# Both feed-forward halves between the two kinds of scores in a slot with one step of attention, and values behind the second scores

## The edit

In a slot with one step, the second half of the feed-forward's product is issued directly behind the first, ahead of the step's first scores, where it was issued behind them. In every slot the values of a step, where it has some, are issued behind its second scores and not ahead of them. Only TensorE's order changes; the other engines' orders, the banks and all waits stay.

```diff
-            def step(n, c, s, i, half):
+            def step(n, c, s, i, half, alone):
+                if i is not None and quad2(i):
+                    scores_T(c, i)
                 if i is not None and values_at(i):
                     values(c, *values_at(i))
-                if i is not None and quad2(i):
-                    scores_T(c, i)
                 if n < NB:
                     feed_forward(n, s, half)
+                    if alone:
+                        feed_forward(n, s, 1)
                 if i is None:
                     return
                 if rows_at(i) is not None:
...
-                    for half in range(2):
-                        step(n, c, s, steps[half] if half < len(steps) else None, half)
+                    for half in range(1 if len(steps) == 1 else 2):
+                        step(n, c, s, steps[half] if half < len(steps) else None, half, len(steps) == 1)
```

## The computation

```python
x = x + layernorm(L0_attn(layernorm(x)))        # linear attention with decay, 16 heads of 128
x = x + layernorm(L0_ffn(layernorm(x)))         # h = silu(x Wg) * (x Wu); h Wd; inner width 2048
x = x + layernorm(L1_attn(layernorm(x)))        # 32 heads of 16, 8 key heads, causal:
#   scores = q @ k.T / sqrt(16) + mask; attn = softmax(scores); y = attn @ v; y @ wo.T
x = x + layernorm(L1_ffn(layernorm(x)))         # one row per sequence through an MLP, broadcast, gated
```

## The kernel as it stood

| | |
|---|---|
| median of three runs | 3866.43 us |
| span of the profiled execution | 3868.6 us |
| TensorE (PE) busy | 3565.9 us, 92% |
| VectorE (DVE) busy | 2526.1 us, 65% |
| ScalarE (ACT) busy | 1491.5 us, 39% |
| GpSimd (POOL) busy | 1501.4 us, 39% |
| TensorE idle before L2148 (first scores) | 26.2 us, of it 24.9 for the maxima of L1607 |
| TensorE idle before L2162 (second scores) | 17.6 us, of it 17.5 for exp, L1207 |
| TensorE idle before the down products in ps_Y | 14.9 us, of it 9.3 for hT_lo, 3.2 and 2.5 for y_acc |

### Profiler output for the unedited kernel

One profiled execution on the slowest core, in us unless ns is written; L12 is line 12 of the kernel. 1 busy time (PEld: TensorE's weight loads), 2 busy tenths in 40 slices (PEclk: granted clock), 3 DMA queues, 4 the chain that ended last, 5 costly groups with the idle time before them and its releaser, 6 DMA issues.

```text
span 3868.6 us, 50938 instructions
## 1 busy us (share of the span) xinstructions
PE 3565.9 (92%) x18408; PEld 2639.9 (68%) x18408; DVE 2526.1 (65%) x4046; ACT 1491.5 (39%) x2317; POOL 1501.4 (39%) x1834
## 2 busy tenths in 40 slices
PE   7878999999999999999999999999999999988674
PEld 5756786687767876687767876687767886664321
DVE  6755677567765776567664776567764776466348
ACT  5523433434252434434242534434242434316113
POOL 3421462246323552246323552245323652232128
PEclk9989999999999999999999999999999999987789
DMA  6567533355324534354334534354335533333304
GB/s 250 181 222 271 196 135 137 104 204 171 131 99 159 196 120 144 105 213 154 131 105 172 188 108 148 114 213 143 131 105 182 183 123 122 121 102 108 120 22 153
DMA packets 173797, 578.98 MB, mean 150 GB/s; under 512 B 14727, under 2 KB 14983, under 8 KB 168174
## 3 DMA queue, kind: packets, MB, share of 16 engines
q1 hardware_dynamic: 169854, 568.38, 41.3%
q10 hardware_dynamic: 3696, 7.34, 0.5%
HBM read 490.21 MB, written 84.93 MB: 149 GB/s over the span
## 4 chain that ended last, share of the span: by engine, by line
PE 58%; DVE 21%; issue 8%; POOL 7%; ACT 3%; DMA 3%; SPq 0%; DVEq 0%; ACTq 0%; POOLq 0%
PE ps_P L1942 21%; PE ps_Y L1942 9%; PE ps_E L1942 6%; PE ps_O L1942 4%; PE ps_O L2179 4%; PE ps_T L2148 3%; PE ps_E L2162 3%; PE ps_T L1942 2%; DVE roped L1401 2%; DVE pf L1463 2%; DVE stats L1367 1%; DVE ps_T L1600 1%; DVE roped L1395 1%; DVE row_max L1607 1%; POOL X L867 1%
## 5 line engine op out<-in xcount | busy, mean ns | idle before, releaser
L1942 PE MATMUL ps_P<-XnT_hi,w_ring 128*128 128x512 f32 x3328 | 1073.5, 404 | 41.0 <-DVE hf L1627 12.3
L1942 PEld LDWEIGHTS ps_P<-XnT_hi,w_ring 128*128 128x128 f32 x3328 | 602.0, 190 | 210.2 <-issue 73.5
L1942 PE MATMUL ps_P<-XnT_lo,w_ring 128*128 128x512 f32 x1664 | 655.1, 394 | 0.0
L984 POOL TENSOR_TENSOR hT_lo<-hf,hT_hi 128x512 fp32r<-128x512 f32 x128 | 164.8, 1288 | 874.8 <-ACT hT_hi L1055 874.8
L1207 ACT ACTIVATE probs<-ps_E 128x1024 f32<-128x1024 f32 x320 | 328.2, 1026 | 375.6 <-PE ps_E L2162 375.1
L874 POOL TENSOR_TENSOR pT_lo<-pf,pT_hi 128x512 fp32r<-128x512 f32 x256 | 346.3, 1365 | 302.7 <-ACT pT_hi L1055 302.7
L1607 DVE TENSOR_REDUCE row_max<-ps_T 128x4 fp32r<-128x1024 f32 x420 | 375.0, 916 | 10.3
L1942 PEld LDWEIGHTS ps_P<-XnT_lo,w_ring 128*128 128x128 f32 x1664 | 315.2, 189 | 69.9
L1600 DVE TENSOR_TENSOR ps_T<-ps_T,mask 128x512 f32<-128x512 f32 x300 | 176.2, 587 | 280.6 <-PE ps_T L2148 279.3
L1942 PE MATMUL ps_Y<-w_big,hT_hi 128*128 128x512 f32 x848 | 312.8, 414 | 14.9 <-POOL hT_lo L984 9.3
L885 POOL TENSOR_TENSOR sines<-swapped,sinT 128x512 f32<-128x512 f32 x160 | 224.8, 1405 | 171.6 <-ACT swapped L1055 165.4
(11 more groups left out here) (320 smaller groups left out, 7342.5 us busy)
## 6 DMA issues: line engine op xcount, KB each, us to landing
w_ring<-split_dram SPq DMA_DIRECT2D x412, 512.0 KB, 3.5
w_big<-split_dram SPq DMA_DIRECT2D x64, 2048.0 KB, 7.7
dec<-decay SPq DMA_DIRECT2D x32, 1024.0 KB, 5.0
split_dram<-w_ring SPq DMA_DIRECT2D x58, 512.0 KB, 4.2
split_dram<-w_big SPq DMA_DIRECT2D x36, 512.0 KB, 4.8
wo1w<-split_dram SPq DMA_DIRECT2D x8, 2048.0 KB, 7.6
gatew<-split_dram SPq DMA_DIRECT2D x7, 2048.0 KB, 11.9
X<-raw_f SPq DMA_DIRECT2D x46, 256.0 KB, 4.5
```

Of the source, the lines that this page charges most:

```text
L984: pool.tensor_tensor(hT[1][:, m % IC, :], hf[:, m % 2, :], hT[0][:, m % IC, :].bitcast(F32), ALU.subtract).then_inc(*h_lo.hit(n, m))
L1942: last = pe.matmul(dst, stat[s_], mov[m_], start=first_ and k == 0, stop=last_ and k == n - 1, **kw)
```

## Measured

The edit cost 0.6% of the run time.

The changed kernel takes 3891.54 us (median of four runs, 3884.62 to 3892.2) against 3868.08 us for the kernel before in the same set: ratio 1.006, 95% interval 1.0047 to 1.0072. It is slower by 23 us.

What follows compares the result with a forecast made beforehand. Where the change acts, the prediction took TensorE to bound the kernel, with VectorE free on average but not everywhere. 3866 + 21 + 20 - 8 = 3899 us, taken as 3895 because waits may overlap; range 3872 to 3913.

Steps and rivals of the forecast that it cites:

- the first and the third term: Waits for the late sum in bank Y0 at slot 10, +21 us; edges saved by joining the feed-forward's halves, -8 us.
- the second: At slot 7, before the down-products: TensorE waits for the late chain through VectorE, ScalarE and GpSimd, +20 us.
- late sums in bank Y0, slot 10: Sum lands 2.93 us after first scores, TensorE returns after 1.65; 3.0 us a batch, 21 in seven.
- late chain to hT_lo, slot 7: Chain ends 5.03 us after the scores, TensorE needs it after about 4.7; 3.0 us a batch, 20 in all.
- saved edges, seven rounds: Lone-step slots: one change of matmul kind goes, 0.1 to 0.3 us each; 5 to 15 us in all, say 8.
- The strongest way to the other side: If maxima aren't VectorE's last work before the sum: waits shrink, edges save 15 us, about 3855 us; chance of faster 0.08.

## Review

### Why the time rose, and where the prediction was right and wrong

The main cause: in a slot with one attention step the first scores now come later against the feed-forward, while VectorE still handles their mask and maxima ahead of the feed-forward's finished product, and TensorE needs what VectorE makes of that product soon. The numbers that show it: with VectorE alone told to take the product first in the two kinds of slot where this matters, the changed kernel went from 3891.5 to 3844.2 us, faster than the kernel before; with the joined halves alone the kernel took 3898.7 us against 3867.4 for the kernel before in that set, and with the values' move alone 3864.7.

The time forecast was 3895 us with a range of 3872 to 3913, and slower by over 0.2% at 0.84; 3891.5 was measured. The direction and the main mechanism, TensorE waiting for what VectorE gives behind the maxima, were right. That the sum came out near is in good part luck: the first and the third term missed in opposite directions, and the second is near in total but not made up as forecast.

| term, us | predicted | measured |
|---|---|---|
| late sums in bank Y0, slot 10 | +21 | +30.4 (22.7 of them new y_acc waits) |
| late chain to hT_lo, slot 7 | +20 | +17.3 |
| saved edges, seven rounds | -8 | -32.3 (5.5 of it waits, see below) |
| last round and tail | 0 | +8.6 |
| up to the first scores (same program) | 0 | -2.0 |
| sum | +33, taken as +29 | +22 |

Slots are counted in quarters of 12, four to a round: slot 7 makes the last up product, slots 8 to 11 the down products, through one bank, Y0. The measured terms are differences of stretches in the traces. Seven rounds take 2858.9 us before, 2874.3 after, 2843.9 with VectorE taking the product first in slot 10 alone, and 2826.6 with that in slots 7 and 10; last round and tail take 403.1 us before and 411.7 after. The edges are 2826.6 less 2858.9. Terms measured like this are good to some 3 us, by the scatter of the same program in those rounds (2870.8 to 2874.3).

The measured terms are not quite those of the forecast, which priced new waits. The kernel before waits there too, 3.2 us for y_acc behind slot 10 and 2.3 us for hT_lo behind slot 7, and with VectorE taking the product first these 5.5 us are gone as well. They are in the +30.4 and +17.3, and with the other sign in the -32.3. For the edges alone there are two better readings: TensorE's busy time in the seven rounds fell from 2774.0 to 2744.1 us, by 29.9, between the kernel before and the one with the product first in both slots; and the changes of tiling (explained below) fell from 937 to 797, which at 0.2 us each is 28 us.

- **The wait at slot 10 was right.** It was forecast that the sum lands 2.93 us after the first scores and that TensorE comes back after about 1.65 and waits about 1.4 (these two numbers themselves give 1.3). The trace after has 2.92 us, TensorE back after 1.52, and a wait of 1.46. In the first quarter, with no values between, the copy's waits grew from 3.2 to 15.7 us over seven rounds, 1.8 each, against 1.6 forecast. What the forecast had at nothing is TensorE's clock: behind this longest wait, 2.25 us, the granted clock fell to 0.50 in three of the seven rounds, which cost 4.2 us.
- **The chain at slot 7 was right in length (5.03 us forecast, 5.02 measured), but not where and how TensorE waits.** The chain goes from the first scores through VectorE's maxima and its inner result hf, ScalarE's hT_hi and GpSimd's hT_lo to the down products. The forecast had TensorE waiting for hT_lo about 1.5 us more in the first quarter, about 0.5 in one between and about 1.0 in the last. In the first quarter the wait is there (1.18 us in the trace after). In the second, ScalarE first turns the late hf into hT_hi and only then does its exp, and TensorE meets that exp first: 1.09 us of wait there, none at hT_lo, and a slot that is 1.3 us longer. In the third and the last quarter nothing is lost. The 40 steps of first scores end in slot 28 of 48, so the lone steps from slot 31 on have no maxima that could hold up a result. In seven rounds the hT_lo waits grew by 6.0 us and those for exp by 7.6.
- **The step that failed is the size of the saved edges**, taken as 8 us (5 to 15), where 27 to 30 were measured. The prediction counted one change of kind of matmul that goes, worth 0.1 to 0.3 us, at about eight lone steps a batch. What costs is a change of the array's tiling, and the scores of both kinds share theirs (64 x 128), while the values have 128 x 32 and the rest 128 x 128. Around a lone step that has both scores and values, from the first scores ahead of it to the feed-forward of the next slot, there were eight such changes; with the halves joined alone seven, with the values moved alone seven, with both five. Measured from each start of first scores to the same of the kernel before, with the round's first taken off and the median over seven rounds, such a step saved 0.2 us with the join alone, 0.2 with the values alone, and about 0.6 (0.55 to 0.63) with both: 0.2 us for each change of tiling. There are six such steps in a round, 25 us in seven. The two parts of the change are worth more together than apart: over the seven rounds 56 changes of tiling go with the join alone, 42 with the values alone and 140 with both. The Trainium skill, "TensorEngine Tiling (Array Packing)", section "Key Properties", says that changing the tiling mode drains TensorE; these numbers agree in that each change costs time, but don't show what the time goes into.
- **A step was missing: the last round**, which has attention and no feed-forward. There nothing fills the time between attention steps, and towards its end exp follows exp. The values behind the second scores put themselves between one exp and the next: with the values put ahead again in that round alone, the kernel took 3880.9 us where the changed one beside it took 3891.0, and the stretch from the last round's first scores to the end 404.9 us against 411.5. With the join alone that stretch was 403.0 us, as in the kernel before (403.1); with the values' move alone 410.2.
- **The strongest way to the other side was well chosen.** The forecast named VectorE's order as what decides: were the maxima not ahead of the sum, the time would be about 3855 us. With the product taken first in slots 7 and 10 it was 3844.2, lower because the edges had been undersized.

What stays open is how much of the last round's loss is TensorE's lower granted clock there (0.74 against 0.77 before). And no run puts the product first in the kernel before; what that would gain is bounded only by its trace, where the waits at these places are 5.5 us.

### What to carry to other kernels

When work is moved on the bottleneck engine, follow every other engine's fixed order against the new one: here a finished product lay in its bank for 2.6 us while VectorE waited for scores and worked on them, and moving that product ahead on VectorE turned a loss of 23 us into a gain of 23. Group matmuls of the same tiling next to each other, counting changes of tiling rather than changes of kind. And look at the rounds that lack one of the two interleaved streams: an order that costs nothing where the other stream fills in can lie on the chain there. A wait on the bottleneck engine can also cost more than its length, where the clock falls behind it.

### What the runs showed of the hardware

Each change of tiling, that is between 128 x 128, 64 x 128 and 128 x 32 matmuls, cost about 0.2 us of TensorE's time at a granted clock of 1.00. It shows on both sides of a change. In the kernel before, first scores of two matmuls take 0.43 us from their start to the next matmul's when a 128 x 128 one follows, and in the kernel after 0.33 us when second scores of the same tiling follow:

```profile
2030.05 0.50 PE L2148 MATMUL ps_T<-KT,QT 64*128 64x512 f32 x2
2030.38 0.40 PE L2162 MATMUL ps_E<-QT,KT 64*128 64x512 f32 x2
...
2030.71 0.86 PE L2179 MATMUL ps_O<-probs,V 128*32 128x256 f32 x16
```

The other half is the first 128 x 512 matmul behind another tiling: in the kernel after it is 0.34 us ahead of the next, where its successors follow each other every 0.23 to 0.24 us:

```profile
1993.24 0.50 PE L1942 MATMUL ps_Y<-w_big,hT_hi 128*128 128x512 f32 x1
1993.58 0.40 PE L1942 MATMUL ps_Y<-w_big,hT_lo 128*128 128x512 f32 x1
1993.82 0.62 PE L1942 MATMUL ps_Y<-w_big,hT_hi 128*128 128x512 f32 x2
```

A change of kind without a change of tiling costs nothing that shows. In the kernel before, transposes (128 x 128) start 0.23 us behind the last matmul of a down product, the same distance as inside the product:

```profile
2000.72 0.39 PE L1942 MATMUL ps_Y<-w_big,hT_hi 128*128 128x512 f32 x1
2000.95 0.60 PE L2134 MATMUL ps_P<-ident_dec,k_pack 128*128 128x128 f32 x4
```

The longest of the new waits also cost clock. In the four profiled executions with the 2.25 us wait ahead of slot 11 of the first quarter, the granted clock fell from 1.00 (2.4 GHz) to 0.50 (1.2 GHz) around its end, from 0.4 us ahead of it to 1.3 us behind, in 15 of 28 rounds, and the slot took 6.8 to 7.0 us there instead of 5.5. In the four without that wait (0.5 us in two of them, none in the others) it did so in none of 28. At the lower clock the matmuls of a down product follow each other every 0.43 us, as in this row and the next of the kernel after, instead of every 0.23:

```profile
1939.32 0.51 PE L1942 MATMUL ps_Y<-w_big,hT_hi 128*128 128x512 f32 x1 [2.25 <-DVE y_acc L1635]
...
1940.49 0.63 PE L1942 MATMUL ps_Y<-w_big,hT_lo 128*128 128x512 f32 x1
1940.92 0.63 PE L1942 MATMUL ps_Y<-w_big,hT_hi 128*128 128x512 f32 x1
```
